# Longer distances between producer and consumer at five places of a four-stage transformer-layer kernel

## Chip, cores and metric

One Trainium2 chip. The program runs on all 8 cores, each with its own two sequences and its own feed-forward weights; nothing is exchanged between cores. The time is the device time of the slowest core in microseconds (us), as a median of runs.

## The reference

The input is 16 sequences of 2048 tokens with 1024 features; a core has two of them (4096 tokens). With `LN` for a layer norm without scale or shift:

```
h  = LN(x);  q, k, v = h Wq', h Wk', h Wv'                 (4 heads of 256)
attn  = softmax(q k' + causal mask) v
A_mem = (elu(q)+1) mem / ((elu(q)+1) z + 1e-6)
x1 = x + (g A_mem + (1-g) attn) Wo' + bo,   g = sigmoid(beta)
y  = x1 + ((LN(x1) W1' + b1) W2' + b2)                      (inner width 4096)
```

There is no nonlinearity between W1 and W2, so the kernel first multiplies them into one 1024 x 1024 matrix M.

## The kernel before

Every value that goes through a matmul is held as two bf16 parts (a high part, and a low part that is the rest), and every product is three matmuls of 128x128 by 128x512: high-high, high-low, low-high. The high part is a copy on ScalarE (ACT), the low part a subtraction on VectorE (DVE). The program is written engine by engine: each engine has one queue in program order, and semaphores connect them. Where a thing stands in an engine's queue is written out by hand. There are four stages, each a block of its own, and a block ends when all engines and the DMAs that it waits for are through.

1. **Fold** (`setup_*`). M is built in two halves of 512 columns (`osl`), each from 32 chunks of W1 and W2 accumulated in all eight PSUM banks `pb`. At the end of a half the eight banks are drained: ACT copies a bank's high part into the staging tile `mst` (L413), DVE subtracts for the low part (L480), and GpSimd's (POOL's) queue stores 256 KB to DRAM (L538, `store_m`). There are two staging tiles, so the copy of bank g waits for the store of bank g-2. In the first drain ACT also copies two broadcasts of the first norm's statistics (L294). DVE's chunk work (L424, L428) of the next half is queued behind the drain, and PE's matmuls (L506) wait for it. The second drain ends the stage: SyncE waits for the stores.
2. **Projection** (`proj_*`). Eight blocks n of 512 tokens. For each block PE makes 24 tiles i (8 of q, 8 of k, 8 of v), 24 matmuls each (L753), into banks i modulo 4. Tiles 2h and 2h+1 of q give head h; ACT and DVE make `sqf` and its parts `sqhl` (L648 the low one). `a_mem(a)` (L711 on, matmuls L724 and L731) multiplies them with the memory and gives the denominator; it stands in PE's queue after the tiles 3, 5, 7 and, for the last head, 8. `den_copy` (L614, ACT), `am_out` (DVE: reciprocal L654, two products L660) and `store_am` (POOL) for it stand at tile 4, 6, 8 and 9.
3. **Attention** (`attn_*`). A list of 320 tiles of 128 keys by up to 512 queries; 32 blocks n of 16, 12, 8, 4, 16, ... tiles, so four blocks make a cycle. In step s PE makes the scores of tile s into bank s modulo 3 (L1028, `S`) and, 24 steps behind, the product of probabilities and values (L1070, `PV`) of tile s-24 into banks 4 and 5. ACT copies the scores out (L925), DVE keeps the running maximum (L983), subtracts it (L969), ACT takes exponentials (L932, L934), DVE makes the low part (L997), POOL sums (L1102). A score tile's bank is free when DVE's L983 has read it, one step and more later. When a block's last PV is done (step s-1 = LAST+24), PE makes its denominators (L1083). In the next step s ACT first copies banks 4 and 5 out (`mixf`, L917), DVE takes the reciprocal (L950, L954), and PE broadcasts it over all partitions into bank 6 (L1052, semaphore `pe_rb`), between S and PV of the step. The PV of that step is the first of the next block and waits for L917. One step on, DVE multiplies `mixf` with the broadcast (L963), POOL adds the memory part (L1110), two steps on ACT makes the high part (L942), then POOL the low one (L1118); these all stand in the same queues as the tiles' work.
4. **Tail** (`tail_*`). Stage st has eight W tiles (output projection of block st, L1282, sum x1 on DVE L1220) and eight Y tiles (second matrix for block st-1, L1303, output on DVE L1228). POOL sums x1 into `sacc` (L1337). `norm_at` places the second norm of block m = n-1 in the W tiles of block n, and that of the last block in the Y tiles of block 6: after tile 0 PE takes the mean (L1315), at tile 1 DVE subtracts it (L1240, 8 pieces), ACT squares (L1195), POOL sums the squares (L1352, L1356), after tile 3 PE takes the variance (L1321), and at tile 4 come root, reciprocal (L1246), eight products (L1250), eight high parts on ACT (L1206) and eight low parts on DVE (L1255) into `ln2`. The first write of `ln2` for block m waits until all Y tiles of block m-1 have read it:

```
if m >= 1 and c == 0:
    e.wait_ge(pe_ff, 8 * m)
```

Of the kernel before, what the change touches and what calls it, by code (L numbers as in the profile page):

```python
# [26 lines left out]
def _build_nc():  # L27
# [105 lines left out]
    dve_m = sem("dve_m")  # L133
    st_m = [sem(f"st_m{i}") for i in range(2)]
    pe_be = sem("pe_be")
# [178 lines left out]
    wost = sb(e1, "wost", 2048, BF16)  # L314
    mst = [sb(e1, f"mst{i}", 1024, BF16) for i in range(2)]
    bacc = sb(e1, "bacc", 1024)
# [17 lines left out]
    def setup_sync(e):  # L334
# [36 lines left out]
        load_xt(e, 1)  # L371
        for i in range(2):
            e.wait_ge(st_m[i], 16 * 8)
        e.wait_ge(st_wo, 16 * 8)

    def setup_scalar(e):
        e.wait_ge(ld_beta, 16)
        e.activation(gt[:, 0:H], betab[:], AF.Sigmoid).then_inc(act_sig, 1)
        for n in range(2 * NI):
# [27 lines left out]
            if c == NI - 1:  # L407
                for it in range(8):
                    g = osl * 8 + it
                    e.wait_ge(pe_fin, g + 1)  # L410
                    if g >= 2:
                        e.wait_ge(st_m[g % 2], 16 * (g // 2))
                    e.copy(mst[g % 2][:, 0:512], pb[it][:]).then_inc(act_m, 1)  # L413
                    if osl == 0 and it in (2, 3):
                        stat_copy(e, 0, it - 2, pb[it - 2])

    def setup_vector(e):
# [3 lines left out]
        for n in range(2 * NI):  # L421
# [54 lines left out]
            if c == NI - 1:  # L476
                for it in range(8):
                    g = osl * 8 + it
                    e.wait_ge(act_m, g + 1)
                    e.tensor_tensor(mst[g % 2][:, 512:1024], pb[it][:],  # L480
                                    mst[g % 2][:, 0:512],
                                    op=OP.subtract).then_inc(dve_m, 1)
# [51 lines left out]
    def store_m(e, osl):  # L534
        for it in range(8):
            g = osl * 8 + it
            e.wait_ge(dve_m, g + 1)
            e.dma_start(out=m_s[:, :, it, osl * 512:osl * 512 + 512],  # L538
                        in_=mst[g % 2][:].rearrange("p (a d) -> p a d", a=2)
                        ).then_inc(st_m[g % 2], 16)  # L540

# [59 lines left out]
    def proj_scalar(e):  # L601
# [15 lines left out]
        for n in range(NBLK):  # L617
            for i in range(24):
                T = 24 * n + i
                if i in (4, 6):  # L620
                    den_copy(4 * n + i // 2 - 2)
                if i in (8, 9):
                    den_copy(4 * n + i - 6)
                e.wait_ge(pe_qkv, T + 1)
# [18 lines left out]
    def proj_vector(e):  # L643
# [70 lines left out]
    def proj_tensor(e):  # L714
# [19 lines left out]
        for n in range(NBLK):  # L734
            lnt = lnr[n % 2]
            for i in range(24):
# [25 lines left out]
                if i in (3, 5, 7):  # L762
                    a_mem(4 * n + (i - 3) // 2)
                if i == 8:
                    a_mem(4 * n + 3)

    def proj_gpsimd(e):
# [8 lines left out]
        for n in range(NBLK):  # L776
            b, t = n // 4, n % 4
            for i in range(24):
# [221 lines left out]
    def attn_tensor(e):  # L1000
        for s in range(STEPS):
# [35 lines left out]
            if s in BCAST:  # L1037
# [9 lines left out]
                inst.then_inc(pe_mb, 1)  # L1047
            n = block_at(s - 25)
            if n >= 0:
                e.wait_ge(dve_rc, n + 1)  # L1050
                for a in range(4):
                    inst = e.matmul(  # L1052
                        pb[6][:, a * 128:a * 128 + 128],
                        dcol[:, 4 + a:5 + a].broadcast_to([128, 128]),
                        idnf[:], start=True, stop=True)
                inst.then_inc(pe_rb, 1)
            g = s - LV
            if 0 <= g < NG:
# [16 lines left out]
                if g == LAST[n]:  # L1075
# [6 lines left out]
                    for a in range(4):  # L1082
# [70 lines left out]

    def norm_at(kind, n, t):


        m = -1
        if kind == "W" and n >= 1:
            m = n - 1
        if kind == "Y" and n == NBLK - 2:  # L1160
            m = NBLK - 1
        return m

# [19 lines left out]
    def tail_scalar(e):  # L1183
        for st in range(NBLK + 1):
            for kind, n, t in tail_stage(st):
                m = norm_at(kind, n, t)
                if m < 0:
                    continue
                if t == 1:
                    for c in range(NCH):  # L1190
                        k = 8 * m + c
                        e.wait_ge(dve_xc2, k + 1)
                        if k >= 2:
# [3 lines left out]
                                     ).then_inc(act_sq2, 1)  # L1197
                if t == 4:
                    e.wait_ge(pe_var, m + 1)
                    e.activation(sd2[:], pb[5][:], AF.Sqrt, bias=small[:, 0:1]  # L1200
                                 ).then_inc(act_sd2, 1)
                    for c in range(NCH):
                        e.wait_ge(dve_ln2, 8 * m + c + 1)
                        if m >= 1 and c == 0:
                            e.wait_ge(pe_ff, 8 * m)
                        e.copy(ln2[:, c * 512:c * 512 + 512],  # L1206
                               xc[:, c * 512:c * 512 + 512]
                               ).then_inc(act_2h, 1)

    def tail_vector(e):  # L1210
        for st in range(NBLK + 1):
            for kind, n, t in tail_stage(st):
# [11 lines left out]
                else:  # L1224
                    e.wait_ge(pe_ff, k + 1)
                    if k >= 4:
# [4 lines left out]
                        op0=OP.add, op1=OP.add).then_inc(dve_out, 1)  # L1231
                m = norm_at(kind, n, t)
                if m < 0:
                    continue
                if t == 1:
                    e.wait_ge(pe_mean, m + 1)
                    if m >= 1:
                        e.wait_ge(dve_2l, 8 * m)
                    for c in range(NCH):
# [3 lines left out]
                                        ).then_inc(dve_xc2, 1)  # L1243
                if t == 4:
                    e.wait_ge(act_sd2, m + 1)
                    e.reciprocal(r2[:], sd2[:]).then_inc(dve_r2, 1)  # L1246
                    e.wait_ge(dve_r2, m + 1)
                    for c in range(NCH):
# [4 lines left out]
                    for c in range(NCH):  # L1253
                        e.wait_ge(act_2h, 8 * m + c + 1)
                        e.tensor_tensor(  # L1255
                            ln2[:, 4096 + c * 512:4608 + c * 512],
                            xc[:, c * 512:c * 512 + 512],
                            ln2[:, c * 512:c * 512 + 512],
                            op=OP.subtract).then_inc(dve_2l, 1)

    def tail_tensor(e):
        for st in range(NBLK + 1):
            for kind, n, t in tail_stage(st):
# [23 lines left out]
                else:  # L1287
# [11 lines left out]
                    for c in range(NCH):  # L1299
                        for p in range(3):  # L1300
                            so = (p // 2) * 8192 + c * 1024 + t * 128
                            mo = (p % 2) * 4096 + c * 512
                            inst = e.matmul(bank[:], rb[:, so:so + 128],  # L1303
                                            ln2[:, mo:mo + 512],
                                            start=(c == 0 and p == 0),
                                            stop=(c == NCH - 1 and p == 2))
                    inst.then_inc(pe_ff, 1)
                m = norm_at(kind, n, t)
                if m < 0:
                    continue  # L1310
                if t == 0:
# [5 lines left out]
                if t == 3:  # L1317
                    e.wait_ge(pool_ss, 8 * (m + 1))
# [5 lines left out]
    def tail_gpsimd(e):  # L1324
        for st in range(NBLK + 1):
            for kind, n, t in tail_stage(st):
# [12 lines left out]
                else:  # L1339
# [3 lines left out]
                                in_=outb[t % 4][:]).then_inc(st_y[t % 4], 16)  # L1343
                m = norm_at(kind, n, t)
                if m >= 0 and t == 1:
# [74 lines left out]
```

## Time and profile before

| what | value |
|---|---|
| median of 3 runs | 3154.76 us (3152.39 to 3159.09) |
| the profiled execution's own time | 3183.55 us |
| its span, slowest core (core 0) | 3181.8 us |
| its span, core 4 | 3152.6 us |
| busy PE, DVE, ACT, POOL (core 0) | 3013.8, 1706.9, 1026.6, 947.1 us |
| stages on core 4, from PE's first matmul | fold to 389, projection to 1542, attention to 2416, tail to the end |

An engine's busy time is what its instructions took; a wait is put down to the instruction that ended it. A timeline row has the start in us from the span's start, the duration of the group, engine, line, operation, tiles, shapes, the number of instructions, and in brackets how long the engine had been idle before and what ended that. The granted clock is 1.00 at TensorE's level of 2.4 GHz and 0.50 at 1.2 GHz.

### The profile page before, as it was taken

How to read it: one execution, taken by the hardware profiler on the slowest of the kernel's cores; microseconds unless marked ns; L12 is line 12 of the kernel's file. 1: busy time of each engine (PE TensorE's matmuls, PEld its weight loads, DVE VectorE, ACT ScalarE, POOL GpSimd, SP SyncE). 2: the span in 40 equal slices, each digit the busy share in tenths (PEclk: the TensorE clock that was granted, in tenths of full speed). 3: DMA queues.
4: the chain of work that ended last, by engine and by line, in shares of the span. 5: the costliest groups of instructions: out<-in, count | busy, mean ns of one | idle time of the engine just before them, and what ended most of it. 6: DMA issues, size and time to landing. Idle time of an engine off the chain costs nothing. (4 is left out here: it accounts for less than half of the span.)

```text
span 3181.8 us, 44804 instructions; the slowest of 8 cores (3143.8 to 3181.8 us)
## 1 busy us (share of the span) xinstructions
PE 3013.8 (95%) x14421; PEld 1464.6 (46%) x14704; DVE 1706.9 (54%) x2540; ACT 1026.6 (32%) x1862; POOL 947.1 (30%) x992
## 2 busy tenths in 40 slices
PE   8989799999999999999899999999997999999997
PEld 3434344444444444444455555555553444444443
DVE  6647463645455463633378777777774332332342
ACT  4334222222212122211366665665663110100120
POOL 0000112121111212121156555665665322212230
PEclk9989899999999999999999999999998999999999
DMA  7766613131322313112423132322324312222101
GB/s 239 223 205 208 205 63 103 69 108 60 113 79 94 108 65 97 66 56 99 157 74 126 67 108 93 127 74 80 120 94 130 92 49 79 77 73 75 45 20 40
DMA packets 102646, 322.91 MB, mean 101 GB/s; under 512 B 14864, under 2 KB 16144, under 8 KB 96016
## 3 DMA queue, kind: packets, MB, share of 16 engines
q1 hardware_dynamic: 73360, 227.73, 22.8%
q0 software_dynamic: 29056, 92.30, 8.1%
q8 instruction: 121, 1.98, 0.3%
q14 instruction: 109, 0.89, 0.1%
HBM read 210.93 MB, written 109.05 MB: 101 GB/s over the span
## 5 line engine op out<-in xcount | busy, mean ns | idle before, releaser
L753 PE MATMUL pb<-ln,ra 128*128 128x512 bf16 x2508 | 638.3, 380 | 20.8 <-PEq L542 18.1
L1102 POOL TENSOR_TENSOR psr<-psr,sring 128x512 f32<-128x512 f32 (+3 forms) x288 | 338.2, 1174 | 257.9 <-ACT sring L934 252.8
L753 PEld LDWEIGHTS pb<-ln,ra 128*128 128x128 bf16 x2560 | 251.1, 98 | 330.0 <-issue 40.5
L677 DVE TENSOR_TENSOR qst<-pb,qst 128x512 bf16<-128x512 f32 x192 | 132.7, 691 | 494.3 <-ACT qst L627 340.0
L506 PE MATMUL pb<-w2hl,w1hl 128*128 128x512 bf16 x1505 | 337.4, 385 | 28.2 <-DVE w2hl L428 26.6
L1303 PE MATMUL pb<-ln,rb 128*128 128x512 bf16 x1506 | 335.0, 382 | 7.7 <-DVE ln L1255 6.2
L753 PE MATMUL pb<-rb,ln 128*128 128x512 bf16 x1505 | 331.0, 379 | 1.6
L627 ACT CAST qst<-pb 128x512 bf16<-128x512 f32 x192 | 112.4, 585 | 681.5 <-PE pb L753 673.4
L784 POOL DMA_DIRECT2D qk_s<-qst x128 | 88.0, 688 | 689.1 <-DVE qst L677 689.1
L997 DVE TENSOR_TENSOR pring<-sring,pring 128x512 bf16<-128x512 f32 (+1 forms) x320 | 265.9, 831 | 7.3 <-ACT sring L934 7.2
L983 DVE TENSOR_TENSOR mxr<-pb,mxr 128x512 f32<-128x512 f32 (+3 forms) x288 | 172.0, 597 | 157.6 <-ACT sring L925 154.5
L506 PEld LDWEIGHTS pb<-w2hl,w1hl 128*128 128x128 bf16 x1536 | 151.7, 99 | 213.2 <-issue 39.8
L1303 PEld LDWEIGHTS pb<-ln,rb 128*128 128x128 bf16 x1536 | 151.3, 99 | 191.3 <-issue 12.8
L932 ACT ACTIVATE pring<-sring 128x512 bf16<-128x512 f32 (+1 forms) x320 | 181.3, 567 | 165.8 <-DVE sring L969 149.5
L753 PEld LDWEIGHTS pb<-rb,ln 128*128 128x128 bf16 x1536 | 150.3, 98 | 181.2
L1028 PE MATMUL pb<-ra 128*128 128x512 bf16 (+3 forms) x935 | 205.3, 358 | 10.7 <-PEq L799 7.3
L1070 PE MATMUL pb<-pring,rb 128*128 128x512 bf16 (+3 forms) x942 | 207.7, 359 | 6.2 <-DVE pring L997 4.8
L1028 PE MATMUL pb<-rb 128*128 128x512 bf16 (+3 forms) x932 | 207.2, 357 | 4.1 <-DVE mxr L983 2.2
L1070 PE MATMUL pb<-pring,ra 128*128 128x512 bf16 (+3 forms) x944 | 208.5, 357 | 0.8
L925 ACT COPY sring<-pb 128x512 f32<-128x512 f32 (+1 forms) x320 | 164.3, 514 | 107.6 <-PE pb L1028 52.9
L1228 DVE SCALAR_TENSOR_TENSOR outb<-pb,beT,x 128x512 f32<-128x512 f32 x64 | 47.8, 750 | 273.5 <-PE pb L1303 273.5
L753 PE MATMUL pb<-ln,rb 128*128 128x512 bf16 x503 | 190.6, 379 | 0.4
(118 smaller groups left out, 3827.9 us busy)
## 6 DMA issues: line engine op xcount, KB each, us to landing
w1f<-w SPq DMA_DIRECT2D x64, 512.0 KB, 4.3
qk_s<-qst POOLq DMA_DIRECT2D x128, 256.0 KB, 2.5
w2f<-w2t SPq DMA_DIRECT2D x64, 256.0 KB, 4.6
xnat<-x SPq DMA_DIRECT2D x32, 512.0 KB, 4.5
xT<-xt SPq DMA_DIRECT2D x64, 256.0 KB, 7.9
am_s<-amb POOLq DMA_DIRECT2D x64, 256.0 KB, 3.4
v_s<-qst POOLq DMA_DIRECT2D x128, 128.0 KB, 2.4
ra<-qk_s SPq DMA_DIRECT2D x16, 1024.0 KB, 11.8
```

Of the source, the lines that this page charges most:

```text
L506: inst = e.matmul(pb[it][:], a_, b_, start=(c == 0 and p == 0), stop=(c == NI - 1 and p == 2))
L627: e.copy(qst[T % 4][:, 0:512], pb[T % 4][:]).then_inc(act_hi, 1)
L677: e.tensor_tensor(qst[T % 4][:, 512:1024], pb[T % 4][:], qst[T % 4][:, 0:512], op=OP.subtract).then_inc(dve_lo, 1)
L753: inst = e.matmul(pb[T % 4][:], st_, mv_, start=(c == 0 and p == 0), stop=(c == NCH - 1 and p == 2))
L925: e.copy(sl(g, c0), pb[g % 3][:, c0:512]).then_inc(act_s, 1)
L932: e.activation(pl(g, 0, c0), sl(g, c0), AF.Exp).then_inc(act_ph, 1)
L983: e.tensor_tensor(mx[:, c0:512], pb[g % 3][:, c0:512], mx[:, c0:512], op=OP.max).then_inc(dve_mx, 1)
L997: e.tensor_tensor(pl(g, 1, c0), sl(g, c0), pl(g, 0, c0), op=OP.subtract).then_inc(dve_pl, 1)
L1028: inst = e.matmul(pb[g % 3][:, c0:512], reg[:, ko:ko + 128], reg[:, qo + c0:qo + 512], start=(c == 0 and p == 0), stop=(c == 1 and p == 2 ...
L1070: inst = e.matmul(pb[4 + c][:, c0:512], reg[:, vo:vo + 128], pl(g, p % 2, c0), start=(i == 0 and p == 0), stop=(g == LAST[n] and p == 2))
L1102: e.tensor_tensor(ps[:, c0:512], ps[:, c0:512], sl(g, c0), op=OP.add).then_inc(pool_sum, 1)
L1303: inst = e.matmul(bank[:], rb[:, so:so + 128], ln2[:, mo:mo + 512], start=(c == 0 and p == 0), stop=(c == NCH - 1 and p == 2))
```

## The change

1. Eight staging tiles `mst` and eight semaphores in the fold in place of two; the copy of bank g waits for nothing in the first half and for the store of bank g-8 in the second.
2. In the projection the last head's memory product stands after tile 9 instead of 8, and its `den_copy`, `am_out` and `store_am` at tile 10 instead of 9.
3. In attention the broadcast of the denominators stands at the end of PE's step, after PV, instead of between S and PV.
4. In the tail the mean and variance of block m (m >= 1) are taken in the Y tiles of block m-1, one half stage earlier; products and parts (`norm_at`) for m = 1 to 6 stand at W tile 0 of block m+1.
5. The norm of the last block is written into `ra` (the space of an already used input) and not into `ln2`, and waits for `pe_ff` 48, not 56.

```diff
-    mst = [sb(e1, f"mst{i}", 1024, BF16) for i in range(2)]
+    mst = [sb(e1, f"mst{i}", 1024, BF16) for i in range(8)]
...
                     e.wait_ge(pe_fin, g + 1)
-                    if g >= 2:
-                        e.wait_ge(st_m[g % 2], 16 * (g // 2))
-                    e.copy(mst[g % 2][:, 0:512], pb[it][:]).then_inc(act_m, 1)
+                    if g >= 8:
+                        e.wait_ge(st_m[it], 16)
+                    e.copy(mst[it][:, 0:512], pb[it][:]).then_inc(act_m, 1)
...
-                if i in (8, 9):
-                    den_copy(4 * n + i - 6)
+                if i in (8, 10):
+                    den_copy(4 * n + i // 2 - 2)
...
-                if i in (8, 9):
-                    am_out(4 * n + i - 6)
+                if i in (8, 10):
+                    am_out(4 * n + i // 2 - 2)
...
-                if i == 8:
+                if i == 9:
                     a_mem(4 * n + 3)
...
-                if i in (8, 9):
-                    store_am(4 * n + i - 6)
+                if i in (8, 10):
+                    store_am(4 * n + i // 2 - 2)
...
-            n = block_at(s - 25)
-            if n >= 0:
-                e.wait_ge(dve_rc, n + 1)
-                for a in range(4):
-                    inst = e.matmul(
-                        pb[6][:, a * 128:a * 128 + 128],
-                        dcol[:, 4 + a:5 + a].broadcast_to([128, 128]),
-                        idnf[:], start=True, stop=True)
-                inst.then_inc(pe_rb, 1)
             g = s - LV
             if 0 <= g < NG:
...
                     inst.then_inc(pe_den, 1)
+            n = block_at(s - 25)
+            if n >= 0:
+                e.wait_ge(dve_rc, n + 1)
+                for a in range(4):
+                    inst = e.matmul(
+                        pb[6][:, a * 128:a * 128 + 128],
+                        dcol[:, 4 + a:5 + a].broadcast_to([128, 128]),
+                        idnf[:], start=True, stop=True)
+                inst.then_inc(pe_rb, 1)
...
+    def mean_at(kind, n):
+        if kind == "W":
+            return 0 if n == 1 else -1
+        return n + 1 if n + 1 < NBLK else -1
+
+    def norm_at(kind, n):
+        if kind == "W":
+            return n - 1
+        return NBLK - 1 if n == NBLK - 2 else -1
+
+    def ln_tile(n, hl, c):
+        o = hl * 4096 + c * 512
+        if n == NBLK - 1:
+            return ra[:, 16384 + o:16896 + o]
+        return ln2[:, o:o + 512]
...
+                m = norm_at(kind, n)
+                if m >= 0 and t == (4 if m in (0, NBLK - 1) else 0):
                     for c in range(NCH):
                         e.wait_ge(dve_ln2, 8 * m + c + 1)
-                        if m >= 1 and c == 0:
-                            e.wait_ge(pe_ff, 8 * m)
-                        e.copy(ln2[:, c * 512:c * 512 + 512],
-                               xc[:, c * 512:c * 512 + 512]
+                        if c == 0 and m >= 1:
+                            e.wait_ge(pe_ff, 8 * min(m, NBLK - 2))
+                        e.copy(ln_tile(m, 0, c), xc[:, c * 512:c * 512 + 512]
                                ).then_inc(act_2h, 1)
```

The pieces at tiles 0, 1, 3 and 4 that took `norm_at(kind, n, t)` for the mean, the subtraction, the squares, the variance and the reciprocal now take `mean_at(kind, n)`.

## Rows read from the trace of the kernel before

**Rows 1.** Spans and mean granted clock, two of the eight cores.

```profile
core 0: 3181.8 us, clock 0.967
...
core 4: 3152.6 us, clock 0.978
```

**Rows 2.** Waits of PE on core 4: total us, times, longest us.

```profile
PE pb L506 <- DVE w2hl L428: 25.6, 3, 12.5
PE pb L1321 <- POOL ssac L1356: 24.9, 8, 3.9
PE pb L724 <- DVE sqhl L648: 19.2, 8, 2.5
PE pb L753 <- PEq L542: 17.3, 1, 17.3
PE pb L1052 <- DVE dcol L954: 16.1, 11, 2.0
...
PE pb L1028 <- DVE mxr L983: 6.3, 8, 1.1
PE pb L1303 <- DVE ln L1255: 6.0, 1, 6.0
```

**Rows 3.** Windows, core 0: stretch, PE busy (count), granted clock, DMA share, GB/s.

```profile
1916.00:1918.00 2.00, 2.00 (x10) 0.81 0.21 72
```

**Rows 4.** Timeline, core 4, middle of the fold: start, us, instruction [idle before].

```profile
180.02 0.60 ACT L294 COPY rB<-pb 128x512 f32<-128x512 f32 x1
...
189.12 1.05 ACT L383 CAST w1hl<-w1f 128x1024 bf16<-128x1024 f32 x1
...
192.35 4.97 PE L506 MATMUL pb<-w2hl,w1hl 128*128 128x512 bf16 x15 [12.48 <-DVE w2hl L428]
```

**Rows 5.** Timeline, core 4, end of the fold.

```profile
366.88 1.06 ACT L413 CAST mst<-pb 128x512 bf16<-128x512 f32 x2
...
369.43 1.52 POOL L538 DMA_DIRECT2D m_s<-mst  x2
...
385.19 0.69 POOL L538 DMA_DIRECT2D m_s<-mst  x1 [0.50 <-DVE mst L480]
...
389.34 5.03 PE L753 MATMUL pb<-ln,ra 128*128 128x512 bf16 x13 [17.30 <-PEq L542]
```

**Rows 6.** Timeline, core 4, PE, projection: three of the eight waits at L724.

```profile
452.83 2.75 PE L724 MATMUL pb<-sqhl,memhl 128*128 128x512 bf16 x12 [2.52 <-DVE sqhl L648]
...
595.27 4.25 PE L724 MATMUL pb<-sqhl,memhl 128*128 128x512 bf16 x12 [2.38 <-DVE sqhl L648]
...
1168.19 4.44 PE L724 MATMUL pb<-sqhl,memhl 128*128 128x512 bf16 x12 [2.38 <-DVE sqhl L648]
```

**Rows 7.** Timeline, core 4, one of seven cycles of four attention blocks.

```profile
1764.56 0.42 DVE L983 TENSOR_TENSOR mxr<-pb,mxr 128x256 f32<-128x256 f32 x1 [3.22 <-ACT sring L925]
...
1765.36 1.46 PE L1028 MATMUL pb<-ra 128*128 128x512 bf16 x6
...
1776.04 1.29 DVE L963 TENSOR_TENSOR mixf<-mixf,pb 128x512 f32<-128x512 f32 x2 [0.33 <-PE pb L1052]
...
1785.12 1.06 ACT L917 COPY mixf<-pb 128x512 f32<-128x512 f32 x2
...
1786.92 1.13 PE L1052 MATMUL pb<-idnf,dcol 128*128 128x128 f32 x8 [1.71 <-DVE dcol L954]
...
1799.06 1.46 PE L1028 MATMUL pb<-ra 128*128 128x512 bf16 x6 [1.10 <-DVE mxr L983]
```

**Rows 8.** Timeline, core 4, tail stages.

```profile
2955.88 41.60 PE L1303 MATMUL pb<-ln,rb 128*128 128x512 bf16 x192
...
3069.90 2.05 PE L1321 MATMUL pb<-ssac,invd 128*128 128x512 f32 x2 [2.90 <-POOL ssac L1356]
...
3082.07 4.91 DVE L1250 TENSOR_TENSOR xc<-xc,r 128x512 f32<-128x512 f32 x8 [0.17 <-DVE r L1246]
...
3099.23 43.81 PE L1303 MATMUL pb<-ln,rb 128*128 128x512 bf16 x192 [5.98 <-DVE ln L1255]
```

More of the change, by code:

```diff
@@ L133, in _build_nc @@
     dve_m = sem("dve_m")
-    st_m = [sem(f"st_m{i}") for i in range(2)]
+    st_m = [sem(f"st_m{i}") for i in range(8)]
     pe_be = sem("pe_be")
@@ L371, in setup_sync @@
         load_xt(e, 1)
-        for i in range(2):
-            e.wait_ge(st_m[i], 16 * 8)
+        for i in range(8):
+            e.wait_ge(st_m[i], 32)
         e.wait_ge(st_wo, 16 * 8)
@@ L479, in setup_vector @@
                     e.wait_ge(act_m, g + 1)
-                    e.tensor_tensor(mst[g % 2][:, 512:1024], pb[it][:],
-                                    mst[g % 2][:, 0:512],
+                    e.tensor_tensor(mst[it][:, 512:1024], pb[it][:],
+                                    mst[it][:, 0:512],
                                     op=OP.subtract).then_inc(dve_m, 1)
@@ L538, in store_m @@
             e.dma_start(out=m_s[:, :, it, osl * 512:osl * 512 + 512],
-                        in_=mst[g % 2][:].rearrange("p (a d) -> p a d", a=2)
-                        ).then_inc(st_m[g % 2], 16)
+                        in_=mst[it][:].rearrange("p (a d) -> p a d", a=2)
+                        ).then_inc(st_m[it], 16)
     with nc.Block() as block:
@@ L1152, in tail_stage @@
         return out
[L1154 to L1162, printed above, removed]
+    def mean_at(kind, n):
[11 more added lines that the diff above has]
+        return ln2[:, o:o + 512]
     def tail_sync(e):
@@ L1185, in tail_scalar @@
             for kind, n, t in tail_stage(st):
[L1186 to L1189, printed above, removed]
+                m = mean_at(kind, n)
+                if m >= 0 and t == 1:
                     for c in range(NCH):
@@ L1197, in tail_scalar @@
                                      ).then_inc(act_sq2, 1)
-                if t == 4:
+                if m >= 0 and t == 4:
                     e.wait_ge(pe_var, m + 1)
@@ L1231, in tail_vector @@
                         op0=OP.add, op1=OP.add).then_inc(dve_out, 1)
[L1232 to L1235, printed above, removed]
+                m = mean_at(kind, n)
+                if m >= 0 and t == 1:
                     e.wait_ge(pe_mean, m + 1)
@@ L1243, in tail_vector @@
                                         ).then_inc(dve_xc2, 1)
-                if t == 4:
+                if m >= 0 and t == 4:
                     e.wait_ge(act_sd2, m + 1)
                     e.reciprocal(r2[:], sd2[:]).then_inc(dve_r2, 1)
+                m = norm_at(kind, n)
+                if m >= 0 and t == (4 if m in (0, NBLK - 1) else 0):
                     e.wait_ge(dve_r2, m + 1)
@@ L1255, in tail_vector @@
                         e.tensor_tensor(
[L1256 to L1259, printed above, removed]
+                            ln_tile(m, 1, c), xc[:, c * 512:c * 512 + 512],
+                            ln_tile(m, 0, c), op=OP.subtract
+                            ).then_inc(dve_2l, 1)
     def tail_tensor(e):
@@ L1301, in tail_tensor @@
                             so = (p // 2) * 8192 + c * 1024 + t * 128
-                            mo = (p % 2) * 4096 + c * 512
                             inst = e.matmul(bank[:], rb[:, so:so + 128],
-                                            ln2[:, mo:mo + 512],
+                                            ln_tile(n, p % 2, c),
                                             start=(c == 0 and p == 0),
@@ L1307, in tail_tensor @@
                     inst.then_inc(pe_ff, 1)
[L1308 to L1311, printed above, removed]
+                m = mean_at(kind, n)
+                if m >= 0 and t == 0:
                     e.wait_ge(pool_s, 8 * (m + 1))
@@ L1316, in tail_tensor @@
                              ).then_inc(pe_mean, 1)
-                if t == 3:
+                if m >= 0 and t == 3:
                     e.wait_ge(pool_ss, 8 * (m + 1))
@@ L1343, in tail_gpsimd @@
                                 in_=outb[t % 4][:]).then_inc(st_y[t % 4], 16)
-                m = norm_at(kind, n, t)
+                m = mean_at(kind, n)
                 if m >= 0 and t == 1:
```

## The prediction

> **What bounds the kernel now.** I read the spans and clocks of the cores first [rows 1], then the waits of PE [rows 2], then timelines around each wait [rows 4 to 8]. The profiled execution took 3183.55 us, its slowest core 3181.8 us at a granted clock of 0.967; core 4, on the other die, took 3152.6 us at 0.978 [rows 1]. The median of the runs, 3154.76 us, is what core 4 shows, so durations come from core 4 and the sum is made against the median; against the profiled execution it is the same, since core 0 has the same waits, and what it has more is clock. PE is the bound: its waits on core 4 are the seven entries of [rows 2], about 115 us, and the rest is back-to-back matmuls (192 in 41.60 us, 0.216 us each [rows 8]). A wait is paid with PE's time, and sometimes a second time, because the clock falls behind it. All five hand-overs lie at such waits. A change below 0.2% (6.3 us) can't be told from none.
>
> **1. Fold, first drain.** PE waits 12.48 us [rows 4] for DVE's work on the next chunk, which stands behind the drain. With eight staging tiles no copy waits for a store. But the copies of banks 3 to 7 still stand behind ACT's two statistics copies, which need PE's broadcasts after its last matmul, so nothing moves before 180.02 [rows 4]. Then four copies follow at 0.48 us (two take 1.06 us, each 0.58 [rows 5]): ACT's L383 starts at 180.02 + 5 x 0.48 = 182.4 and not at 189.12 [rows 4]. DVE, which waits for ACT in this drain, keeps up. That gives 6.7 us; 5.8 us of waiting are left. **Second drain:** POOL's eight stores start 0.83 us apart when nothing holds them (two in 1.52 us, each 0.69 [rows 5]); the last one starts at 369.43 + 7 x 0.83 = 375.2 and not at 385.19, 10.0 us earlier, and the projection starts 4.15 us behind it, as now (385.19 to 389.34) [rows 5]. If 2 MB of stores in a row are bound by the DMA and not by their issue, 2 to 4 us of this are lost. Together -16.7 us, between -12 and -18.
>
> **2. Projection.** PE waits 19.2 us at eight places [rows 2], 2.38 to 2.52 us each [rows 6], for DVE's low part, which DVE can only do behind tile 8's own. One tile later (24 x 0.216 = 5.2 us) that is long done, so the wait goes. Nothing else is late: the reciprocal and the two products move by a tile on DVE, whose load at tiles 9 to 16 is the same in sum, tile 10's bank is next needed at tile 14, and ACT's and POOL's parts move along in their queues. Where the clock fell behind the wait, the 12 matmuls took 4.25 us and not 2.75 [rows 6]; that is so in three of the eight (4.25 to 4.44 us), 1.6 us each. So 19.2 + 3 x 1.6 = 24.0: -24.0 us, between -19 and -32 (all eight).
>
> **3. Attention.** The broadcast (L1052) waits 16.1 us at 11 places, at most 2.0 us [rows 2]: the last block of each of seven cycles, and four in the drain at the end. The reading "16 us go" is what I don't believe. Behind S, PV now comes first, six matmuls, 6 x 0.216 = 1.30 us, and the broadcast ends 1.30 us later in the 20 or so blocks where it did not wait. DVE's L963 waits for it (it is ended by it even now, 0.33 us [rows 7]), and behind L963 in DVE's queue are the subtraction, the maximum and the low part of the tiles; behind those, ACT's exponentials; POOL's L1110 needs L963's result, and ACT's L942, and with it the next score copy L925, needs L1110's. So the whole chain of DVE, ACT and POOL moves by 1.30 us. Where does PE feel it? (a) Behind the second block of a cycle, DVE's L983 ends at 1764.56 + 0.42 = 1764.98, and the S that needs its bank starts at 1765.36 [rows 7]: 0.38 us to spare, so about +1.0 us with the semaphore's delay. (b) The third block's broadcast delays L963 at 1776.04, POOL's L1110 and ACT's L917 at 1785.12 [rows 7]. In the last block PE is through with S at 1786.92 - 1.71 = 1785.2; the first PV needs both copies of L917, which end at 1785.12 + 1.06 + 1.30 = 1787.5. So the 1.71 us become a wait of 2.3 us for ACT, and some 12 us on, the S at 1799.06, which already waits 1.10 us for L983 [rows 7], starts 1.30 us later. Sum per cycle 1.0 + 1.3 = 2.3 us, seven cycles +16.1. In the drain three more broadcasts come 1.3 us later in a chain where PE only waits: +4. The wait of 2.3 us is like those in [rows 6], where the clock fell at three of eight, 1.6 us each: +4. Together +24 us. Bounds: if the chain has room that I don't see, all that is left is the 1.71 us turned into 1.03 (L917 at 1786.18 against 1785.2): 7 x 0.68, -5 us. The upper one is the second rival's +62. I take +24, since (b) follows from rows that already wait on each other.
>
> **4. Second norm.** PE waits 24.9 us, eight times, for the sum of squares [rows 2]. Mean and variance of m >= 1 move from W tiles to Y tiles, but the distance from tile 0 to tile 3 is the same and so is what lies between: DVE's eight subtractions, ACT's squares, POOL's eight sums. The last block is done so even now, in Y tiles, and PE waits 2.90 us there [rows 8]. So this costs and brings nothing (from -3 to +3 us, since POOL issues a store in a Y tile where it adds up a sum in a W tile). The products and low parts at W tile 0 hold DVE for 2 x 4.91 us [rows 8], and the sums x1 of tiles 1 to 4 wait behind them; PE needs the first of those at tile 5, five tiles or 26 us on, so they are covered.
>
> **5. Last norm.** PE waits 5.98 us between Y tiles of blocks 6 and 7, since `ln2` may only be written when block 6 is through, and the 192 matmuls behind it take 43.81 us against 41.60 with the full clock [rows 8]. Written into `ra`, the high parts follow the products, which run from 3082.07 for 4.91 us, and as many low parts take another 4.91 and end at 3091.9, before PE is through with block 6 at 3099.23 - 5.98 = 3093.2 [rows 8]. -5.98 - 2.2 = -8.2 us, between -6 and -8.
>
> **Sum.** -16.7 - 24.0 + 24 + 0 - 8.2 = -24.9 us: 3154.8 - 24.9 = **3130 us**; with the terms' own bounds, without the rivals, 3115 to 3145.
>
> The stretches of clock 0.81 on core 0 in the middle of busy matmuls [rows 3] are neither of the levels 1.2 and 2.4 GHz and explain the 29 us between the dies. The Trainium skill, "TensorE: Matmul & The Clock Gate", What's actually happening and the warnings behind Seeing it yourself, says that a peak-current limiter takes a die to 13/16 of its clock while three or more of its cores run dense matmuls; by that rule all dense stages of all cores would run at 0.81, before and after, and the sum would stand. The trace agrees with the level and not with the duration: core 4's mean is 0.978 [rows 1].
>
> **Rivals.**
> - *The attention chain has room* (26%). For it: neither DVE nor ACT is busy all the time in this stage, so a delay could be made up. Against: L963 is ended by L1052 even now, and S by L983 [rows 7]. Then part 3 is -5, the sum -53.7: 3101 us.
> - *The attention chain has no room anywhere* (7%), the slower end. Place: L1052 to L963 in every block. Price: 31 x 1.30 = 40 us, and the clock falls at both long waits of each cycle, 14 x 1.6 = 22: +62, so +13: 3168 us. It decides from +55 on in part 3. Against: behind the first block of a cycle the tiles are full and DVE has time to make it up.
> - *Denser matmuls bring the slow clock to the die that sets the time* (7%). Price: 3181.8 - 3152.6 = 29.2 us [rows 1], so +4: 3159 us, no change. For it: core 0 [rows 3]; against: core 4 has the same program and hardly any of it.
> - *The change doesn't do what it says in the projection* (5%): PE waits at L724 for something else, such as the bank of the product before. Then -24 is 0: 3154 us. Against: DVE's products for the third head end ahead of the low part that is waited for now.
>
> **How the numbers follow.** My forecast has 55%. Faster by over 0.2%: it and the first rival, 81%. Same: the third and fourth, 12%. Slower: the second, 7%. The range runs from just under the first rival (3099) to 3150, the forecast's upper end and 5 us; out of it are the second and third rival, the fourth and a little at the lower end, 2 in 10.
>
> **What would show it.** Right: L506's wait at half fold about 5.8 us, L753's first about 7.3; no wait at L724; L1321's eight waits unchanged, near 25 us; L1303's 6.0 gone; in attention new waits of L1070 for ACT's L917, about 2.3 us seven times, more at L1028 for L983, and a cycle of four blocks 2.3 us longer than now. Wrong: a cycle as long as now or shorter (the chain has room), L1321's waits gone (the distance did grow), or a wait left at L724.

## The result and the profile after

The changed kernel takes 3126.35 us (median of four runs, 3124.28 to 3126.83), the kernel before 3154.82 us beside it: a ratio of 0.9907 with a 95% interval of 0.989 to 0.9924, 28.5 us less. The forecast was 3130. Some executions of any of these kernels run at a lower granted clock on one die or both and take longer; the ratios compare the others.

Spans and mean granted clock of three cores; the two dies are alike now, at 0.982, so what core 0 had lost at the clock of 0.81 [rows 1, 3] is not in this execution:

```profile
core 0: 3125.3 us, clock 0.982
...
core 4: 3116.5 us, clock 0.983
...
core 7: 3124.2 us, clock 0.982
```

PE's waits on core 4, in the order of their sums (total us, times, longest); L1324 answers to L1321 in [rows 2], L1061 to L1070, L1083 to L1052:

```profile
PE pb L1324 <- POOL ssac L1359: 24.1, 8, 3.9
PE pb L506 <- DVE w2hl L428: 20.1, 3, 9.7
PE pb L1061 <- ACT mixf L917: 18.2, 9, 2.4
PE pb L1028 <- DVE mxr L983: 14.0, 14, 1.8
PE pb L753 <- PEq L542: 9.9, 1, 9.9
PE pb L1061 <- DVE pring L997: 7.4, 6, 3.1
...
PE pb L1083 <- DVE dcol L954: 0.9, 1, 0.9
```

The entry for L724 and the one of 6.0 us at L1303 [rows 2] are gone. The broadcast's waits for the reciprocal (`dcol`) were 16.1 us; in their place stand 18.2 us for ACT's mixf copy, the 6.3 us for the maximum have become 14.0, and PE's waits for the low part of the probabilities (L997), most of them in the drain at the end of the stage, have grown from 5.0 us to 7.4. In the kernel before that entry was:

```profile
PE pb L1070 <- DVE pring L997: 5.0, 5, 2.3
```

The waits for the sum of squares are still eight, 24.1 us in place of 24.9.

The stages, from the first matmul of each stage on a core to that of the next (L753, L1028, L1282 or L1288, in the view of one line's instructions), as means over the eight cores in us:

| stage | before | after | difference | forecast |
|---|---|---|---|---|
| fold | 388.4 | 374.0 | -14.4 | -16.7 |
| projection | 1154.7 | 1126.9 | -27.8 | -24.0 |
| attention | 865.9 (cores 6 and 7) | 888.9 | +23.0 | +24 |
| tail | 738.8 | 730.7 | -8.1 | -8.2 |
| sum | | | -27.3 | -24.9 |

For attention before, only cores 6 and 7 can be used: cores 0 to 3 took 896 to 897 us each, with some 160 us of it at the clock of 0.81, cores 4 and 5 took 874, core 4 with some 30 us at it; in the changed kernel core 4 has none and core 7 some 2 us (counted in stretches of 2 us).

**Fold.** The middle of the fold on core 4, to be read beside [rows 4]: L383 follows the statistics copy by 2.4 us and not by 9.1, and PE waits 5.84 us and not 12.48:

```profile
179.79 0.60 ACT L294 COPY rB<-pb 128x512 f32<-128x512 f32 x1
...
182.18 1.12 ACT L383 CAST w1hl<-w1f 128x1024 bf16<-128x1024 f32 x1
182.22 2.83 POOL L538 DMA_DIRECT2D m_s<-mst  x4 [0.29 <-issue]
...
185.47 9.78 PE L506 MATMUL pb<-w2hl,w1hl 128*128 128x512 bf16 x37 [5.84 <-DVE w2hl L428]
```

The end of the fold, beside [rows 5]: eight copies in one go, eight stores issued in 5.81 us, and the last of them starts some 6.3 us before the projection's first matmul, where it was 4.15. The eight stores took 5.2 us from issue to landing in the median, against 2.7 us with two staging tiles, and the 16 DMA engines were 96% busy or more for most of the time from 362 to 369 us:

```profile
358.29 4.00 ACT L413 CAST mst<-pb 128x512 bf16<-128x512 f32 x8
...
360.85 5.81 POOL L538 DMA_DIRECT2D m_s<-mst  x8
...
372.29 3.15 PE L753 MATMUL pb<-ln,ra 128*128 128x512 bf16 x7 [9.91 <-PEq L542]
```

**Attention.** The cycle that answers to [rows 7]:

```profile
1723.31 0.42 DVE L983 TENSOR_TENSOR mxr<-pb,mxr 128x256 f32<-128x256 f32 x1 [3.23 <-ACT sring L925]
...
1723.88 1.46 PE L1028 MATMUL pb<-ra 128*128 128x512 bf16 x6 [0.91 <-DVE mxr L983]
...
1735.74 1.28 DVE L963 TENSOR_TENSOR mixf<-mixf,pb 128x512 f32<-128x512 f32 x2 [1.51 <-PE pb L1083]
...
1744.82 1.06 ACT L917 COPY mixf<-pb 128x512 f32<-128x512 f32 x2
...
1746.03 1.46 PE L1061 MATMUL pb<-pring,ra 128*128 128x512 bf16 x6 [2.40 <-ACT mixf L917]
...
1747.32 1.05 PE L1083 MATMUL pb<-idnf,dcol 128*128 128x128 f32 x8
...
1758.77 1.46 PE L1028 MATMUL pb<-ra 128*128 128x512 bf16 x6 [1.79 <-DVE mxr L983]
```

Each step of the chain can be read here. L963 (the multiplication by the broadcast) now waits 1.51 us for it (L1083), where it was 0.33. The maximum (L983) behind the second block of the cycle ends at 1723.73, and the S behind it, which had 0.38 us to spare, waits 0.91 us. In the last block PV waits 2.40 us for L917, and the S behind waits 1.79 us for the maximum, where it was 1.10. From one such PV to the next, in a cycle with no slow clock behind either wait:

```profile
2069.60 1.46 PE L1061 MATMUL pb<-pring,rb 128*128 128x512 bf16 x6 [2.41 <-ACT mixf L917]
...
2176.94 1.46 PE L1061 MATMUL pb<-pring,ra 128*128 128x512 bf16 x6 [2.41 <-ACT mixf L917]
```

That is a cycle of 107.34 us; the mean of the six from 1638.10 to 2284.27 is 107.70, since the clock falls behind some of these waits: the six matmuls at 1853.63 took 2.32 us and not 1.46.

**Tail.** The last norm, beside [rows 8]: the low parts (L1262) run from 3059.02 for 4.90 us, PE goes on from block 6 to block 7 at 3065.22 without a wait, 1.3 us behind the end of the low parts, and the wait at the variance is 2.89 us, as it was:

```profile
3041.87 2.01 PE L1324 MATMUL pb<-ssac,invd 128*128 128x512 f32 x2 [2.89 <-POOL ssac L1359]
...
3054.20 4.90 DVE L1257 TENSOR_TENSOR xc<-xc,r 128x512 f32<-128x512 f32 x8 [0.17 <-DVE r L1251]
...
3059.02 4.90 DVE L1262 TENSOR_TENSOR ra<-xc,ra 128x512 bf16<-128x512 f32 x8
...
3065.22 35.13 PE L1308 MATMUL pb<-ra,rb 128*128 128x512 bf16 x159
```

### The profile page after: what moved, and what is told of

It is laid out like the page before. It is cut to its first block and busy times, and to the rows that moved or that the text cites. A ratio compares the mean times of both kernels' runs of the same rounds, so it can differ in the third digit from the quotient of the medians.

```text
span 3125.3 us, 45087 instructions; the slowest of 8 cores (3115.7 to 3125.3 us)
## 1 busy us (share of the span) xinstructions
PE 2996.9 (96%) x14704; PEld 1458.1 (47%) x14704; DVE 1709.3 (55%) x2540; ACT 1026.3 (33%) x1862; POOL 947.9 (30%) x992
## 5 line engine op out<-in xcount | busy, mean ns | idle before, releaser
L753 PE MATMUL pb<-ln,ra 128*128 128x512 bf16 x2560 | 643.9, 380 | 9.3 <-PEq L542 9.3
L753 PEld LDWEIGHTS pb<-ln,ra 128*128 128x128 bf16 x2560 | 250.8, 98 | 320.0 <-issue 29.8
L753 PE MATMUL pb<-rb,ln 128*128 128x512 bf16 x1536 | 332.8, 379 | 0.0
L1308 PE MATMUL pb<-ln,rb 128*128 128x512 bf16 x1344 | 302.7, 387 | 0.0
L997 DVE TENSOR_TENSOR pring<-sring,pring 128x512 bf16<-128x512 f32 (+1 forms) x320 | 267.3, 835 | 7.3 <-ACT sring L934 7.2
L983 DVE TENSOR_TENSOR mxr<-pb,mxr 128x512 f32<-128x512 f32 (+3 forms) x288 | 172.1, 598 | 120.4 <-ACT sring L925 117.0
L753 PEld LDWEIGHTS pb<-rb,ln 128*128 128x128 bf16 x1536 | 150.3, 98 | 181.2
L1061 PE MATMUL pb<-pring,rb 128*128 128x512 bf16 (+2 forms) x960 | 206.8, 354 | 18.7 <-ACT mixf L917 10.6
L1308 PEld LDWEIGHTS pb<-ln,rb 128*128 128x128 bf16 x1344 | 134.1, 100 | 173.9 <-issue 23.9
L1028 PE MATMUL pb<-ra 128*128 128x512 bf16 (+2 forms) x960 | 201.5, 349 | 13.6 <-PEq L799 7.3
L1061 PE MATMUL pb<-pring,ra 128*128 128x512 bf16 (+2 forms) x960 | 204.0, 349 | 7.8 <-ACT mixf L917 7.2
L1028 PE MATMUL pb<-rb 128*128 128x512 bf16 (+2 forms) x960 | 203.5, 348 | 7.1 <-DVE mxr L983 7.1
L753 PE MATMUL pb<-ln,rb 128*128 128x512 bf16 x512 | 194.0, 379 | 0.0
L969 DVE TENSOR_TENSOR sring<-sring,pb 128x512 f32<-128x512 f32 (+1 forms) x320 | 191.2, 597 | 0.0
```

The lines of the kernel that those rows point to most:

```text
L753: inst = e.matmul(pb[T % 4][:], st_, mv_, start=(c == 0 and p == 0), stop=(c == NCH - 1 and p == 2))
L969: e.tensor_tensor(sl(g, c0), sl(g, c0), pb[(3, 7)[n % 2]][:, c0:512], op=OP.subtract).then_inc(dve_sub, 1)
L983: e.tensor_tensor(mx[:, c0:512], pb[g % 3][:, c0:512], mx[:, c0:512], op=OP.max).then_inc(dve_mx, 1)
L997: e.tensor_tensor(pl(g, 1, c0), sl(g, c0), pl(g, 0, c0), op=OP.subtract).then_inc(dve_pl, 1)
L1028: inst = e.matmul(pb[g % 3][:, c0:512], reg[:, ko:ko + 128], reg[:, qo + c0:qo + 512], start=(c == 0 and p == 0), stop=(c == 1 and p == 2 ...
L1061: inst = e.matmul(pb[4 + c][:, c0:512], reg[:, vo:vo + 128], pl(g, p % 2, c0), start=(i == 0 and p == 0), stop=(g == LAST[n] and p == 2))
```

## The experiments

All are edits of the changed kernel, and none changes what is computed; each time is given beside 3126.35 us. The stage times are those of the cores of a run, taken as above.

**The broadcast back between S and PV.**

```diff
@@ attn_tensor
                 inst.then_inc(pe_mb, 1)
+            n = block_at(s - 25)
+            if n >= 0:
+                e.wait_ge(dve_rc, n + 1)
...
+                inst.then_inc(pe_rb, 1)
             g = s - LV
...
-            n = block_at(s - 25)
...
-                inst.then_inc(pe_rb, 1)
```

> The changed kernel with part 3 undone: PE broadcasts the reciprocal between S and PV again. Theory (the broadcast one PV later delays the chain of DVE, ACT and POOL, and PE pays for it): attention on core 4, from the first score matmul to the first tail matmul, falls from 887 us to about 875, the 18 us of waits of PV for ACT's mixf copy and half of the 14 us for the running maximum go, the 16 us of waits for dcol come back, and the time falls by 10 to 16 us, to 3110 to 3116. Rival (attention got longer for another reason, such as what the projection leaves behind or the clock): attention stays near 887 us and the time near 3126. Rival (the move was worth its 16 us of waits): slower, about 3131 to 3142.

3102.91 us, ratio 0.9835 (0.9819 to 0.985): 23.4 us less than the changed kernel. Attention is 865.6 to 866.8 us on all eight cores, and the two waits are as in [rows 2]:

```profile
PE pb L1052 <- DVE dcol L954: 16.1, 11, 1.7
...
PE pb L1028 <- DVE mxr L983: 6.5, 8, 1.1
```

The same point of two cycles in this run, 104.73 us apart:

```profile
2061.43 1.13 PE L1052 MATMUL pb<-idnf,dcol 128*128 128x128 f32 x8 [1.71 <-DVE dcol L954]
...
2166.16 1.13 PE L1052 MATMUL pb<-idnf,dcol 128*128 128x128 f32 x8 [1.71 <-DVE dcol L954]
```

The cause is shown: the move alone costs all that attention got longer. The size was expected too small (10 to 16 us), since I took core 4's 874.5 us of before for the reference, which holds some 30 us at the clock of 0.81; the forecast's +24 was the better number. Without a slow clock a cycle of the changed kernel is 2.61 us longer (107.34 against 104.73). Over the eight cores its stage is 22.7 us longer than in this run: 18.1 us in the six full cycles between the first and the last of the long waits (3.0 each, slow clock included), 1.4 us before the first and 3.2 us behind the last.

**Only the last block of a cycle behind PV.** In each step one of two places is taken, by `n % 4 == 3`.

```diff
-            if n >= 0:
+            if n >= 0 and n % 4 == 3:
```

> The changed kernel, but only the last block of each cycle of four (the one that waited for dcol before) has its broadcast behind PV; the other three have it between S and PV. Theory (the loss comes from the broadcasts that did not wait and now delay DVE): no wait of S for the maximum behind the second block of a cycle (0.9 us seven times now), the wait of PV for ACT's copy in the last block falls from 2.4 to about 1.0 us, and attention takes as long as with the broadcast back, 872 to 877 us, since what PE gains in the last block it gives back at the next wait for the maximum. Rival (the loss comes from the last block, where both copies of ACT are waited for): attention stays at 885 us or more.

3103.35 us, ratio 0.9836 (0.9821 to 0.9852), attention 865.5 to 866.9 us: the same as with all broadcasts back, and again below the 872 to 877 expected, which rested on the same reference. PE's waits on core 4:

```profile
PE pb L1028 <- DVE mxr L983: 11.3, 8, 1.8
...
PE pb L1070 <- ACT mixf L917: 7.8, 7, 1.1
...
PE pb L1052 <- DVE dcol L954: 3.1, 3, 1.1
```

The block that had been waiting is 7.8 us in seven waits for ACT now, 1.1 each, where it was 1.7; what PE gains there it pays at the maximum, 11.3 us against 6.5. So the hand-over that the change was to relieve brought nothing and cost nothing, and the other broadcasts are what costs.

**One block of a cycle at a time**, by `n % 4 == 0`, `1` and `2` in the same edit. Of these only the stages of the profiled execution are read.

> The changed kernel, but of the blocks of a cycle only the first has its broadcast behind PV; the others have it between S and PV. Theory (behind the first block the tiles are full and DVE makes up 1.3 us before PE needs it): attention as with all broadcasts back, 866 us, within 1.5. Rival (every broadcast that comes later costs): 870 us or more.

Attention takes 868.2 to 869.3 us on six cores (cores 6 and 7, at 893, spent 160 us of it at the clock of 0.81): 2.5 us more than 866 and not within 1.5. The wait list shows more only in the drain, where PE's waits for L997 are 5.2 us on core 4 against 3.1 with all broadcasts back. But the full cycles are longer too, 105.04 us against 104.73:

```profile
2060.67 1.13 PE L1052 MATMUL pb<-idnf,dcol 128*128 128x128 f32 x8 [1.72 <-DVE dcol L954]
...
2165.71 1.13 PE L1052 MATMUL pb<-idnf,dcol 128*128 128x128 f32 x8 [1.72 <-DVE dcol L954]
```

Over the six cores 1.8 of the 2.5 us lie in the six full cycles, 0.30 each. It is a wait too short to be listed. PE's first PV of the next block, which needs both copies of L917, now stands right behind S and starts 0.14 us after the copies end (2099.91 + 1.05 = 2100.96), 0.3 us later than S alone would let it:

```profile
2099.72 1.24 PE L1028 MATMUL pb<-ra 128*128 128x512 bf16 x5
...
2099.91 1.05 ACT L917 COPY mixf<-pb 128x512 f32<-128x512 f32 x2
...
2101.10 1.45 PE L1070 MATMUL pb<-pring,rb 128*128 128x512 bf16 x6
```

> The changed kernel, but of the blocks of a cycle only the second has its broadcast behind PV. Theory: the S some 11 us on has 0.38 us to spare, so PE waits 0.9 us seven times for the maximum there, and attention takes 6 to 7 us more than the 866 with all broadcasts back, 872 to 873; the waits in the third and fourth block are as with the broadcast back. Rival (the room in front of the third block takes it up): 868 or less.

Attention 874.6 to 875.3 us on six cores (cores 0 and 1, at 898 to 900, had the clock of 0.81): 9 us more, not 6 to 7. The waits on core 6:

```profile
PE pb L1052 <- DVE dcol L954: 15.1, 10, 1.7
PE pb L1028 <- DVE mxr L983: 12.8, 15, 1.1
```

The maximum has 12.8 us in 15 waits and not 6.5 in eight: 6.3 us, seven times 0.9. A cycle is 1.0 us longer (105.74 against 104.73), which makes 7.1 us for seven. The rest, some 1.5 us, is mostly in the drain (on core 6 PE waits 5.6 us for L997 there, against 3.3 with all broadcasts back), which the expectation left out.

> The changed kernel, but of the blocks of a cycle only the third has its broadcast behind PV. Theory: the chain from there to the fourth block's reciprocal moves by 1.3 us, so the wait for dcol in the fourth block grows from 1.7 to 3.0 us, seven times, the S that waits for the maximum behind it starts 1.3 us later, and the clock falls behind several of these waits: attention 875 to 885 us. It is the largest of the three single blocks. Rival (the two long waits need both the third and the fourth block moved): 870 or less.

Cores 2 to 7 ran at lower clocks (0.882 to 0.955 in the mean, spans up to 3425 us), so only cores 0 and 1 can be read, and these spent some 160 us of attention at the clock of 0.81, as core 0 did in the kernel before. They took 906.6 and 905.0 us, against 895.8 and 896.1 there: 9 to 11 us more, at the lower end of what was expected. Since both sides of this difference hold slow clock, it is a rough figure. The wait for dcol on core 0 has its expected 3.0 us:

```profile
PE pb L1052 <- DVE dcol L954: 22.9, 10, 3.0
```

The wait for the maximum behind it is gone on these cores (0.2 us in all), against the expectation; at the slower clock PE comes later there by itself, so that this part stays open. The three single blocks give 2.5, 9 and roughly 10 us, which together come near the 22.7 us of all; that the third is the largest is not shown. In a cycle without slow clock, 0.30 us belong to the first block and 1.0 to the second, so that 1.3 of the 2.61 us are left for the third and fourth together.

**The memory product back after tile 8** (`i in (8, 9)`, `if i == 8: a_mem`).

> The changed kernel with part 2 undone: the last head's memory product stands after tile 8 again. Theory: eight waits of 2.4 us for sqhl come back, the clock falls behind some of them, and the projection takes 22 to 28 us more; the time is 3148 to 3154. Rival (a part of the 25 us by which the projection got shorter is due to the earlier or cleaner start behind the fold): the projection takes 19 us more or less, the time 3145 or lower.

3155.9 us, ratio 1.0004 (0.9994 to 1.0014); the projection takes 1152.2 to 1156.4 us, 29.5 us more in all and 2 us above the 3148 to 3154 expected. The eight waits on core 4 are the old ones:

```profile
PE pb L724 <- DVE sqhl L648: 19.2, 8, 2.5
```

What the clock cost can be added up from windows of 2 us (2 us times the missing share of the clock, over the stage). On core 4 that is 9.4 us in the kernel before and 3.2 in the changed one, 6.2 for three falls behind the waits; on core 7, where it fell at five of the eight, it is 13.2 and 3.2.

**Two staging tiles again** (`mst[g % 2]`, `st_m[g % 2]`).

> The changed kernel with part 1 undone: two staging tiles in the fold. Theory: the projection's first matmul on core 4 is back at 388 to 390 us and not at 372, the two waits are 12.5 and 17 to 18 us, and the time is 14 to 18 us longer, 3140 to 3144. Rival (the earlier start is given back later, in a transfer that is late or in the clock): the fold is 17 us longer but the total by under 8 us.

3143.51 us, ratio 0.996 (0.9942 to 0.9978): 17.2 us more. The projection's first matmul is at 383 to 393 us, 387.3 in the mean, against 374.0. On core 4 it is at 392.9; the expectation named 388 to 390. The mean is 13.3 us later; the total grows by more, since it goes by the slowest core, here one of the latest to start (392.2).

**The whole tail of before, and part 5 alone undone** (`ln_tile` without `ra`, `e.wait_ge(pe_ff, 8 * m)`).

> The changed kernel with the tail stage of before (parts 4 and 5 undone). Theory (only the last norm's place brought something): the wait of 6.0 us between blocks 6 and 7 comes back, the clock falls behind it, the waits for the sum of squares stay eight and about 25 us, and the tail takes 737 to 740 us instead of 730: 3133 to 3136 in all. Rival (an earlier mean and variance brought something too, or cost it): the tail differs from run a6 by over 3 us.

> The changed kernel with part 5 alone undone: mean and variance stand in the Y tiles as in the changed kernel, but the last norm is written into ln2 again and waits for all Y tiles of block 6. Theory: the same tail as with the whole old tail, 737 to 740 us; so part 4 is worth nothing. Rival (part 4 gains): the tail is 733 us or less here. Rival (part 4 costs, and part 5 hides it): 742 us or more.

3133.68 us (0.9936, 0.9923 to 0.9949) with a tail of 737.5 to 738.7 us, and 3135.49 us (0.9952, 0.993 to 0.9975) with a tail of 738.4 to 739.0 us on cores 2 to 7 (cores 0 and 1 took 750 us in a part of lower clock). The tails differ by under a microsecond: the earlier mean and variance are worth nothing, the last norm's place 8 us. In the second of these runs mean and variance stand in the Y tiles as in the changed kernel: PE waits for the squares as ever, and the 6.0 us between blocks 6 and 7 are back:

```profile
PE pb L1322 <- POOL ssac L1357: 24.1, 8, 3.9
...
PE pb L1306 <- DVE ln L1260: 6.0, 1, 6.0
```

**The variance after Y tile 5.** A distance that really grows, for blocks 1 to 6:

```diff
-                if m >= 0 and t == 3:
+                if m >= 0 and t == (3 if m in (0, NBLK - 1) else 5):
                     e.wait_ge(pool_ss, 8 * (m + 1))
...
-                if m >= 0 and t == 4:
+                if m >= 0 and t == (4 if m in (0, NBLK - 1) else 6):
                     e.wait_ge(pe_var, m + 1)
```

> The changed kernel with a distance that really grows: for blocks 1 to 6 PE takes the variance after Y tile 5 and not 3, and root and reciprocal stand at tile 6. Theory (PE's wait for POOL's eight sums is the same 2.9 us as before, because tile 0 to tile 3 is as far as it was): six of the eight waits at the variance go, 17.3 us, and 4 to 9 us of slow clock behind them; the tail takes 705 to 710 us, the time is 3101 to 3106. Rival (POOL is behind for another reason and the wait moves to tile 5): the tail stays above 722 us.

The tail takes 698.1 to 699.3 us on all eight cores, 32 us less than 730.7 and more than the 21 to 26 expected; ratio 0.9815 (0.9798 to 0.9831), which is 3096 us beside the kernel before's 3154.17; expected were 3101 to 3106. Six of the eight waits are gone:

```profile
PE pb L1324 <- POOL ssac L1359: 6.8, 2, 3.9
```

That is 17.3 us; on core 4 the clock lost 22.0 us in the tail of the changed kernel and 7.7 here, 14.3 more. The slow matmuls behind a wait weigh nearly as much as the wait.

**Both: broadcast back and variance after tile 5.**

> The changed kernel with the broadcast back between S and PV and with the variance after Y tile 5 for blocks 1 to 6. Theory: the two gains add up, since they lie in different stages: 866 us of attention and 705 to 710 us of tail, 3078 to 3083 in all, below both kernels. Rival (with fewer waits the matmuls are held at the clock of 0.81 for longer, and take it back): 3095 or more, with a mean clock below 0.98.

3072.56 us (3071.64 to 3073.57), ratio 0.9743 (0.9728 to 0.9757): 82 us below the kernel before and 54 below the changed one, with attention at 865.3 to 866.5 and the tail at 699.3 to 699.9 us. The gains add up, and the clock did not take them back:

```profile
core 3: 3070.8 us, clock 0.988
core 4: 3067.0 us, clock 0.989
```

**ACT's and POOL's parts of the mixed output one step later besides** (`block_at(s - 27)` to `s - 28` for L942, `s - 28` to `s - 29` for L1118).

> The kernel with the broadcast back and the variance at 5, and besides ACT's high part of the mixed output (L942) and POOL's low part one step later in their queues. Theory (L942 waits for POOL's L1110, and the next score copy, DVE's maximum and PE's S wait behind it): PE's waits for the maximum, 6.3 us in all, go or fall by half, and attention takes 860 to 864 us instead of 866, 3066 to 3070 in all. Rival (POOL's and DVE's own work is the bound there, and the wait only changes its name): 866 us as before, or more, as POOL's low part now falls together with other work.

On cores 0, 1, 6 and 7 attention takes 848.1 to 849.6 us, 17 less than in the run before and more than the 2 to 6 expected; cores 2 to 5 took 874 to 876 in the same execution, with some 160 us of it at the clock of 0.81. Its runs spread widely, and the ratio, 0.9757 (0.9708 to 0.9807), doesn't tell it from 0.9743. PE's waits on core 7:

```profile
PE pb L1052 <- DVE dcol L954: 10.5, 11, 2.1
...
PE pb L1028 <- DVE mxr L983: 0.2, 1, 0.2
```

The wait for the maximum has gone, as expected of the link from POOL's L1110 over L942 to the score copy; that the wait for dcol also falls, from 16.1 to 10.5 us, was not. That the stage is shorter on the four cores at full clock is shown, a shorter time of the whole is not.

## Why the prediction came out as it did

**Fold, step 1.** Right in the first drain (5.8 us of waiting forecast, 5.84 measured). In the second the step named both things that happened: the stores start in a row, and 2.2 us are lost since the last one is followed by the projection only after 6.3 us and not 4.15: the stores' 5.2 us to landing against 2.7, with the DMA engines busy from 362 to 369 us, point to the limit that the step named, the DMA and not the issue. L753's wait is 9.9 us, not 7.3. Core 4 gained 17.05 us (389.34 to 372.29), the mean of the cores 14.4, the forecast said 16.7 of core 4 alone.

**Projection, step 2.** The wait went whole and moved nowhere. The term was sized too small: -24.0 was forecast, -27.8 measured. It counted the slow clock in the 12 matmuls behind a wait (1.6 us a time), and on core 4, which has three falls; the clock lost there was 6.2 us and not 4.8, and core 7, with five falls, lost 10. The falls of one core had been taken for all.

**Attention, step 3.** The mechanism was right, against what the wait list suggests: both waits stand where they were placed, with 0.91 us (1.0 forecast) and 2.40 us (2.3 forecast). Behind the last block PE loses 0.69 us at PV (2.40 against 1.71) and 0.69 more at S (1.79 against 1.10), 1.4 where the step had 1.3. The total was +24, measured +23.0, and within it the parts are off and partly cancel. A cycle without slow clock was put at 2.3 us and measured at 2.61: the step put the first block of a cycle at nothing, and it costs 0.30 us, since its PV now waits for ACT's copies directly behind S. Seven cycles are 18.3 us by this, where the step had 16.1. The clock was put at 4 us and makes some 3 us (the six full cycles are 3.0 us longer each in the mean of the cores and not 2.61); where it falls behind the wait of PV, a part of the lost time is taken from the next wait of S, 0.89 us in place of 1.51. The drain was put at 4 us, and some 2 us are left for it.

**Second norm, step 4.** Right: eight waits, 24.1 us, and run a6 beside a5 shows that the move is worth under a microsecond. The products at W tile 0 cost PE nothing.

**Last norm, step 5.** Right: -8.2 forecast, -8.1 measured in the stage; the part alone, undone, costs 8 us.

**The sum.** The fold gained 2.3 us less than forecast, the projection 3.8 us more, and attention cost 1.0 us less, so a part of the closeness of 3130 to 3126.35 is errors that cancel. The prediction also called seven entries all of PE's waits; the list of core 4 has 29 us more, at the starts of stages and in the drain. The change left most of them as they were, and no term of the sum rests on it.

**The rivals.** That the attention chain has room is refuted by the run with the broadcast back. That it has no room anywhere is refuted by the first block alone: a delay of 1.30 us in its broadcast costs 0.30 us a cycle, and the whole stage grew by 23 us and not by 62. A wait left at L724 was the fourth rival; there is none. The clock of 0.81 did not come to the die that sets the time in the changed kernel: its profiled execution has next to none of it. That is no effect of the change, since cores 6 and 7 with the first block moved, cores 0 and 1 with the second and cores 2 to 5 in the last experiment spent some 160 us of attention at it. The Trainium skill's rule of the peak-current limiter ("TensorE: Matmul & The Clock Gate", the warnings in Seeing it yourself) would have it for as long as three cores of a die run dense matmuls; here the best kernel, with the fewest waits for PE, ran at a mean clock of 0.988 to 0.990, so the trace agrees with the level and not with the duration.

## What to carry to other kernels

A broadcast, a small sum or any other step that another engine waits for is not always made cheaper by putting it behind more work of its own engine: in the projection such a move removed a wait, in attention it cost 23 us. Look at who waits for its result, and what stands behind that waiter in its queue. Undo one block of a cycle at a time to see which hand-over pays; the one that shows a wait may be the one that costs nothing. To lengthen a distance, count what lies between producer and consumer before and after: moving both by half a stage leaves it as it was, while two tiles more removed a wait and nearly as much again in clock.

## What was not expected of the hardware

Six waits of 2.9 us in the tail cost 32 us together with the slow clock behind them, 5.3 us each, of which 2.4 are clock (14.3 / 6 on core 4): the granted clock falls from 1.00 to 0.50, TensorE's 1.2 GHz, behind such a wait, and the matmuls that follow run at it. In the changed kernel, on core 4, a stretch in which the wait of 2.89 us begins and one behind its end at 3041.87:

```profile
3038.00:3040.00 2.00, 0.98 (x5) 1.00 0.00 0
...
3042.00:3044.00 2.00, 2.00 (x3) 0.50 0.60 227
```

Behind waits of 2.38 to 2.52 us it fell at three of eight places on core 4 [rows 6] and at five on core 7. The clock of 0.81 comes and goes: in one execution of the kernel before, attention took 896 us on the cores that had some 160 us of it and 866 us on those that had next to none. It need not be a whole die: with the first or the second block alone two neighbouring cores had it, and in the last experiment four cores, two of each die.
